# Down projection of 64 experts in full float32 from raw weights, with split weights kept for gate and up only

### What is the reference?

```python
def reference(x, Wqkv, Wout, gate_w, gate_proj_w, up_proj_w, down_proj_w, c, wmod):
    # x (2,512,256); 16 heads of 128; 64 experts of width 96, top 8; all float32
    sa, ca, ga, sb, cb, gb = (silu(c) @ wmod) in six parts of 256 per batch
    ga, gb = sign * maximum(abs, 0.25) of each
    h = layernorm(x) * (1 + ca) + sa
    x = x + ga * attention(h, Wqkv, Wout)
    h = layernorm(x) * (1 + cb) + sb
    # the feed-forward part, per token:
    routing_weights, selected = top_k(h @ gate_w, 8); routing_weights = softmax(routing_weights)
    gate = h @ gate_proj_w[e]; up = h @ up_proj_w[e]           # (256 -> 96) for each selected e
    out = sum over selected e of weight[e] * ((silu(gate) * up) @ down_proj_w[e])   # 96 -> 256
    return x + gb * out
```

### Which lines change?

The down projection is one plain float32 matmul for each of the three 128-row tiles of a group, of a single float32 copy of the transposed hidden with the raw down weights; its six split matmuls with the high and three with the low hidden part go, and so do the split of the down weights (ScalarE and GpSimd) and the low part of the transposed hidden (VectorE). Gate and up weights are loaded apart from the down weights, the first into eight raw buffers and the second into ten buffers of their own, four of them there during attention. Five split slots take the place of four; group 3 is split during attention, and group 4 is the one that waits for the attention's end.

```diff
--- before.py
+++ after.py
-PARTS = 3
+PARTS, PAIRED = 3, 2
 PAIR = GH * DIM
-RAW, SPLIT = 8, 4
-RAW_EARLY = 2
+EARLY, SPLIT = 4, 5
+RAW, RAW_EARLY = 8, 2
+DOWNS = 10
...
-        we_hi = [sb(ctx, f"we_hi{i}", [P, PARTS, PART], F32R) for i in range(SPLIT)]
-        we_lo = [sb(ctx, f"we_lo{i}", [P, PARTS, PART], F32R) for i in range(SPLIT)]
-        raw = [sb(ctx, f"raw{i}", [P, PARTS, PART]) for i in range(RAW_EARLY)]
+        we_hi = [sb(ctx, f"we_hi{i}", [P, PAIRED, PART], F32R) for i in range(SPLIT)]
+        we_lo = [sb(ctx, f"we_lo{i}", [P, PAIRED, PART], F32R) for i in range(SPLIT)]
+        raw = [sb(ctx, f"raw{i}", [P, PAIRED, PART]) for i in range(RAW_EARLY)]
+        down_w = [sb(ctx, f"down_w{i}", [P, PART]) for i in range(EARLY)]
...
-        wo_hi = [spare_hi[:, i * PAIR:(i + 1) * PAIR] for i in range(2)]
+        wo_hi = [spare_hi[:, 0:PAIR], sb(ctx, "wo_hi1", [P, PAIR], F32R)[:]]
         wo_lo = [spare_lo[:, 0:PAIR], sb(ctx, "wo_lo1", [P, PAIR], F32R)[:]]
-        o_hi, o_lo = spare_lo[:, PAIR:PAIR + GH * P], spare_lo[:, PAIR + GH * P:PAIR + 2 * GH * P]
+        o_hi, o_lo = spare_hi[:, PAIR:PAIR + GH * P], spare_lo[:, PAIR:PAIR + GH * P]
...
-        raw += [sb(ctx, f"raw{i}", [P, PARTS, PART]) for i in range(RAW_EARLY, RAW)]
+        raw += [sb(ctx, f"raw{i}", [P, PAIRED, PART]) for i in range(RAW_EARLY, RAW)]
+        down_w += [sb(ctx, f"down_w{i}", [P, PART]) for i in range(EARLY, DOWNS)]
...
-        ht_hi = [sb(ctx, f"ht_hi{i}", [P, FT, P], F32R) for i in range(2)]
-        ht_lo = [sb(ctx, f"ht_lo{i}", [P, FT, P], F32R) for i in range(2)]
+        hidden_t = [sb(ctx, f"hidden_t{i}", [P, FT, P]) for i in range(2)]
...
-            return n % RAW_EARLY if n < SPLIT else (n - SPLIT + RAW_EARLY) % RAW
+            return n % RAW_EARLY if n < EARLY else (n - EARLY + RAW_EARLY) % RAW
...
-            def load_experts(n):
+            def load_gate_up(n):
                 place = raw_place(n)
                 before = [m for m in range(n) if raw_place(m) == place]
                 if before:
 
-                    for part in range(PARTS):
+                    for part in range(PAIRED):
                         wait_lo(sp, before[-1], part)
-                elif place in (2, 3):
+                elif place in (2, 3, 4):
 
                     sp.wait_ge(qk_ready, DC * HG)
+                elif place in (5, 6, 7):
+
+                    sp.wait_ge(s_ready, HEADS)
+                    if place == 7:
+                        sp.wait_ge(v_ready, HG - 1)
+                        sp.wait_ge(wo_lo_done, HG - 1)
+                sp.dma_start(raw[place][:].rearrange("p a b -> p (a b)"),
+                             experts_in[n][:, 0:PAIRED * PART]).then_inc(raw_loaded[place], 16)
+
+            def load_down(n):
+                place = n % DOWNS
+                if n >= DOWNS:
+
+                    sp.wait_ge(down_done, n - DOWNS + 1)
                 elif place in (4, 5):
 
-                    sp.wait_ge(s_ready, HEADS)
-                    sp.wait_ge(o_done, HG - 1)
-                elif place >= RAW_EARLY:
-
-                    sp.wait_ge(o_done, HG)
-                sp.dma_start(raw[place][:].rearrange("p a b -> p (a b)"), experts_in[n]).then_inc(raw_loaded[place], 16)
+                    sp.wait_ge(v_ready, HG - 1)
+                    sp.wait_ge(wo_lo_done, HG - 1)
+                elif place >= EARLY:
+
+                    sp.wait_ge(v_half_ready, 2)
+                    sp.wait_ge(wo_lo_done, HG)
+                sp.dma_start(down_w[place][:], experts_in[n][:, PAIRED * PART:PARTS * PART]).then_inc(down_loaded[place], 16)
 
...
-            load_experts(0)
+            load_gate_up(0)
             load_wqk(2)
-            load_experts(1)
+            load_gate_up(1)
             load_wqk(3)
             load_wvo(2)
-            load_experts(2)
-            load_experts(3)
+            load_down(0)
+            load_gate_up(2)
+            load_down(1)
+            load_gate_up(3)
             load_wvo(3)
+            load_down(2)
+            load_down(3)
+
+            for n in range(EARLY, EARLY + 3):
+                load_gate_up(n)
 
             sp.wait_ge(pt_ready, GH * (HG - 1))
             load_wmod(wmod_b[:], SHIFT_B, GATE_B, wmod_b_loaded)
-            for n in range(SPLIT, EG):
-                load_experts(n)
+            for n in range(EARLY + 3, DOWNS):
+                load_gate_up(n)
+            load_down(4)
+            load_down(5)
+            for n in range(DOWNS, EG):
+                load_gate_up(n)
+                load_down(n - 4)
+            for n in range(EG - 4, EG):
+                load_down(n)
...
-                for part in range(PARTS):
+                for part in range(PAIRED):
                     low(g - 2, part, early_lo_done)
...
             low(2, GATE, early_lo_done)
+            output_low(HG - 1)
             low(2, UP, early_lo_done)
-            output_low(HG - 1)
-            low(2, DOWN, early_lo_done)
+            for part in range(PAIRED):
+                low(3, part, early_lo_done)
             layernorm_rstd(KT, KT + 1, 3)
-            for part in range(PARTS):
-                low(SPLIT - 1, part, early_lo_done)
-            for n in range(SPLIT, EG):
-                low(n, DOWN, late_lo_done)
 
...
-                    for part in range(PARTS):
+                    for part in range(PAIRED):
                         high(g, part)
                 if g == HG - 1:
 
                     output_high(g)
                     o_high(g - 1)
+                    for part in range(PAIRED):
+                        high(g, part)
                 if g == 0:
...
             act.wait_ge(o_done, HG)
-            for part in range(PARTS):
-                high(SPLIT - 1, part)
+            for part in range(PAIRED):
+                high(EARLY, part)
...
-            def ht_high(n):
+            def ht_copy(n):
                 act.wait_ge(ht_ready, n + 1)
                 if n >= 2:
 
                     act.wait_ge(down_done, n - 1)
-                nc.scalar.activation(ht_hi[n % 2][:].rearrange("p k t -> p (k t)"), ht_bank[n % 2][:, 0:GF],
-                                     ACT.Copy).then_inc(ht_hi_done, 1)
+                nc.scalar.activation(hidden_t[n % 2][:].rearrange("p k t -> p (k t)"), ht_bank[n % 2][:, 0:GF],
+                                     ACT.Copy).then_inc(ht_copied, 1)
 
...
             for n in range(EG + LAG_T):
                 if n >= LAG_T:
-                    ht_high(n - LAG_T)
+                    ht_copy(n - LAG_T)
                 if n < EG:
                     silu(n)
                 if n + SPLIT < EG:
                     high(n + SPLIT, GATE)
                     high(n + SPLIT, UP)
-                if SPLIT <= n < EG:
-                    high(n, DOWN)
 
...
-            def ht_low(n):
-                dve.wait_ge(ht_hi_done, n + 1)
-                nc.vector.tensor_tensor(ht_lo[n % 2][:].rearrange("p k t -> p (k t)"), ht_bank[n % 2][:, 0:GF],
-                                        ht_hi[n % 2][:].rearrange("p k t -> p (k t)").bitcast(F32),
-                                        ALU.subtract).then_inc(ht_lo_done, 1)
-
-            for n in range(EG + LAG_T):
-                if 1 <= n <= EG:
+            for n in range(EG + 1):
+                if n >= 1:
                     weigh(n - 1)
-                if SPLIT <= n + SPLIT - 1 < EG:
+                if n + SPLIT - 1 < EG:
                     low(n + SPLIT - 1, GATE)
-                if n >= LAG_T:
-                    ht_low(n - LAG_T)
-                if SPLIT <= n + SPLIT - 1 < EG:
                     low(n + SPLIT - 1, UP)
...
-                    pe.wait_ge(ht_lo_done, n - 1)
+                    pe.wait_ge(ht_copied, n - 1)
...
             def contract(n):
-                wait_lo(pe, n, DOWN)
-                pe.wait_ge(ht_hi_done, n + 1)
+                pe.wait_ge(down_loaded[n % DOWNS], 16 * (n // DOWNS + 1))
+                pe.wait_ge(ht_copied, n + 1)
                 for k in range(FT):
-                    cols = slice(k * DIM, (k + 1) * DIM)
-                    nc.tensor.matmul(down_bank[:, 0:DIM], ht_hi[n % 2][:, k, :], we_hi[n % SPLIT][:, DOWN, cols],
-                                     start=(n == 0 and k == 0), stop=False)
-                    nc.tensor.matmul(down_bank[:, 0:DIM], ht_hi[n % 2][:, k, :], we_lo[n % SPLIT][:, DOWN, cols], start=False, stop=False)
-                pe.wait_ge(ht_lo_done, n + 1)
-                for k in range(FT):
-                    cols = slice(k * DIM, (k + 1) * DIM)
-                    last = nc.tensor.matmul(down_bank[:, 0:DIM], ht_lo[n % 2][:, k, :], we_hi[n % SPLIT][:, DOWN, cols],
-                                            start=False, stop=(n == EG - 1 and k == FT - 1))
+                    last = nc.tensor.matmul(down_bank[:, 0:DIM], hidden_t[n % 2][:, k, :], down_w[n % DOWNS][:, k * DIM:(k + 1) * DIM],
```

(18 more changed lines are left out.)

### What did one profiled run look like?

The page is one execution under the profiler, slowest core; times in us unless marked ns, Lnnn a source line. Parts: engine busy times, 40 slices in busy tenths (PEclk is TensorE's granted clock), DMA queues, the critical chain, the costliest instruction groups (busy, mean ns, idle before and its releaser), DMA issues.

```text
span 176.5 us, 3278 instructions; the slowest of 8 cores (173.4 to 176.5 us)
## 1 busy us (share of the span) xinstructions
PE 155.4 (88%) x952; PEld 140.3 (80%) x952; DVE 108.6 (62%) x224; ACT 94.9 (54%) x166; POOL 87.6 (50%) x60
## 2 busy tenths in 40 slices
PE   6319999999999999999999939999987988859992
PEld 6309988788898889988988929999986877749992
DVE  0064254696136620775241486999999999998352
ACT  0131367665747663677541535999977666603450
POOL 1011038536797999956894192004564444454440
PEclk9955799999999999999999999999999999996999
DMA  1999999960033070079980699992299920000000
GB/s 16 42 339 358 317 317 346 341 235 4 0 74 163 4 240 29 0 263 276 328 351 8 205 296 309 311 401 89 73 369 270 284 83 0 0 0 4 0 0 30
DMA packets 5744, 29.89 MB, mean 169 GB/s; under 512 B 736, under 2 KB 1248, under 8 KB 3168
## 3 DMA queue, kind: packets, MB, share of 16 engines
q1 hardware_dynamic: 5728, 29.69, 52.8%
HBM read 29.56 MB, written 0.13 MB: 168 GB/s over the span
## 4 chain that ended last, share of the span: by engine, by line
PE 63%; DVE 14%; issue 8%; DMA 5%; ACT 5%; POOL 2%; SPq 0%; DVEq 0%; ACTq 0%; POOLq 0%
DMA wmod_scale_a<-scale_a 5%; PE bank L1063 4%; PE bank L893 4%; PE bank L1072 4%; PE bank L1064 4%; PE bank L845 4%; DVE we_lo L762 4%; PE bank L810 4%; PE bank L812 3%; PE bank L811 3%; PE bank L1083 3%; PE bank L913 3%; PE bank L919 3%; PE bank L912 3%; PE bank L861 3%
## 5 line engine op out<-in xcount | busy, mean ns | idle before, releaser
L346 POOL TENSOR_TENSOR we_lo<-raw,we_hi 128x768 fp32r<-128x768 f32 x24 | 45.8, 1922 | 40.0 <-ACT we_hi L459 40.0
L459 ACT ACTIVATE we_hi<-raw 128x768 fp32r<-128x768 f32 x48 | 37.5, 846 | 1.3 <-PE bank L967 1.3
L762 DVE TENSOR_TENSOR we_lo<-raw,we_hi 128x768 fp32r<-128x768 f32 x24 | 32.8, 1368 | 0.0
L1063 PE MATMUL bank<-we_hi,h_hi 128*128 128x384 f32 x64 | 23.2, 362 | 1.7 <-ACT h_hi L527 1.7
L1064 PE MATMUL bank<-we_lo,h_hi 128*128 128x384 f32 x64 | 21.8, 340 | 0.0
L325 POOL TENSOR_TENSOR probs<-probs,row_inv 128x512 f32<-128x512 f32 x16 | 16.5, 1041 | 10.2 <-DVE row_inv L605 10.1
L538 ACT ACTIVATE ht_hi<-bank 128x384 fp32r<-128x384 f32 x16 | 7.9, 494 | 21.7 <-PE bank L1083 21.7
L1072 PE MATMUL bank<-we_hi,h_lo 128*128 128x384 f32 x64 | 16.6, 342 | 0.0
L775 DVE SCALAR_TENSOR_TENSOR hidden<-bank,kept,silu_g 128x96 f32<-128x96 f32 x64 | 15.7, 305 | 1.4 <-ACT silu_g L546 1.4
L609 DVE TENSOR_TENSOR pt_lo<-bank,pt_hi 128x512 fp32r<-128x512 f32 x16 | 10.7, 687 | 7.6 <-ACT pt_hi L422 7.6
L414 ACT ACTIVATE probs<-bank,neg_max 128x512 f32<-128x512 f32 x16 | 11.0, 688 | 7.5 <-DVE neg_max L600 7.5
(11 more groups left out here) (124 smaller groups left out, 328.6 us busy)
## 6 DMA issues: line engine op xcount, KB each, us to landing
raw<-experts SPq DMA_DIRECT2D x16, 1152.0 KB, 11.7
wqk<-wqk SPq DMA_DIRECT2D x8, 512.0 KB, 10.3
wvo<-wvo SPq DMA_DIRECT2D x4, 1024.0 KB, 11.7
wmod_b<-wmod SPq DMA_DIRECT2D x1, 768.0 KB, 9.0
x_rest<-x SPq DMA_DIRECT2D x1, 384.0 KB, 9.7
wmod_scale_a<-scale_a SPq DMA_DIRECT2D x1, 256.0 KB, 9.1
wmod_shift_a<-wmod SPq DMA_DIRECT2D x1, 256.0 KB, 9.4
wmod_gate_a<-wmod SPq DMA_DIRECT2D x1, 256.0 KB, 7.1
```

Source lines behind the costliest of these rows:

```text
L346: nc.gpsimd.tensor_tensor(we_lo[n % SPLIT][:, part, :], raw[raw_place(n)][:, part, :], we_hi[n % SPLIT][:, part, :].bitcast(F32), ALU.subt ...
L459: nc.scalar.activation(we_hi[n % SPLIT][:, part, :], raw[raw_place(n)][:, part, :], ACT.Copy).then_inc(we_hi_done[part], 1)
L762: nc.vector.tensor_tensor(we_lo[n % SPLIT][:, part, :], raw[raw_place(n)][:, part, :], we_hi[n % SPLIT][:, part, :].bitcast(F32), ALU.subt ...
L1063: nc.tensor.matmul(bank_cols, h2_hi[:, c, :], we_hi[n % SPLIT][:, part, cols], start=(c == 0), stop=False)
```

### What were the times without the change?

| what | value |
|---|---|
| time, 3 runs | 177.79 us median (176.71 to 177.82) |
| span of the profiled execution, slowest core (the page gives no other time for it) | 176.5 us (cores 173.4 to 176.5) |
| TensorE (PE) busy | 155.4 us (88%) |
| VectorE (DVE) / ScalarE (ACT) / GpSimd (POOL) busy | 108.6 / 94.9 / 87.6 us |
| first expert matmul starts, last down matmul ends | 105.9 us, 173.3 us |
| PE / DVE busy in 60 to 100 us | 40.00 / 15.62 us |
| PE / DVE busy in 130 to 160 us | 24.01 / 30.00 us |
| granted TensorE clock at 20 to 150, 150 to 160, 160 to 170, 170 to 176.5 us | 1.00, 0.97, 0.86, 1.00 |
| share of the DMA engines busy at 100 to 120, 120 to 130, 130 to 140, 140 to 150 us | 0.99, 0.37, 1.00, 0.19 |
| VectorE's subtraction for a gate or up part, shortest / median / longest of 24 | 0.941 / 0.948 / 2.566 us |
| VectorE's four weighings of a group | 0.98 us |
| GpSimd's three subtractions for group 3 | 101.5 to 106.9 us |
| GpSimd waits for ScalarE's high weights in 105 to 174 us | 40.0 us, 12 times |

### What was expected?

With VectorE relieved, TensorE was to be the limit throughout the expert stage. The stage's 6.4 us, net of the added float32 passes, plus 2 us ahead of it made 8.4 us off 177.8: 169.4 us, between 166.8 and 173.0.

### What happened to the run time?

Faster: a run takes 4.8% less time than it did.

The changed kernel takes 169.06 us (median of 4 runs, 168.65 to 169.56) beside 177.79 us for the kernel before on the same chip. The ratio is 0.9524, with a 95% interval of 0.9481 to 0.9568: 4.8% faster. It was forecast at 169.4 us. Times and ratios in this document are of fast runs: now and then one die runs slower, as in a fourth run of the kernel before (189.32 us), and such runs are left out.

The account below looks back on a forecast made before the run.

Parts of the forecast that it names:

- The cost: Expert stage, TensorE: three float32 matmuls take about 1.3 us against 1.07, packed group 3.72 us, sixteen groups plus 3.7 us.
- The relief: Expert stage: VectorE needs about 2.8 us a group, under TensorE's 3.7; the stage becomes 61 us, 6.4 less.
- the two reliefs: Expert stage: VectorE loses its hidden subtraction (0.55 us a group), and its weight subtractions lose GpSimd's disturbance (2.35 against 0.95 us).
- The 172 to 174 us expected: Kernel before without VectorE's hidden subtraction: stage shortens by some 4 to 6 us, VectorE still sets the pace in its middle.
- some 2 us: Ahead of the expert stage: GpSimd's three group 3 subtractions move off the normalisation (1.82 us) and column addition (1.50 us).
- no starving: Weight loads: ten down buffers and earlier starts should keep the expert stage supplied.
- the opposite: Loads, 32 pieces in one queue, come late or block attention's weights, nothing is won: 181 us; slower given 0.03.
- The sum: Whole kernel: 6.4 us from the expert stage plus 2 us ahead of it, 8.4 us off 177.8.

### Why was the prediction right, and where two of its sizes were off?

**The outcome.** The change took the kernel from 177.8 to 169.1 us. The main cause is that VectorE no longer paces the expert stage. Before, its list for a group (four weighings, two weight subtractions, the subtraction for the transposed hidden) was disturbed by a GpSimd subtraction running beside it; the change removes both the last item of the list and GpSimd's subtraction. Putting both back into the changed kernel, and nothing else, took it to 175.8 us (0.9912 of the kernel before, against 0.9524), 6.9 us of the 8.5 us that the ratio gives as the gain, and its stage from 60.2 back to 67.0 us. The rest of the gain is a shorter way from attention into the stage.

**The cost, three float32 matmuls for nine split ones.** The prediction put the down projection at 1.3 us a group against 1.07 and the packed group at 3.72 us. The trace shows 1.29 us and a group every 3.72 us: right. The added 3.7 us over 16 groups are paid. When the kernel before was run without GpSimd's late subtractions, TensorE was packed with the cheaper down projection, and its stage from the first expert matmul to the last down matmul was 56.4 us on the cores with full clock, against 60.2 us for the changed kernel: 3.8 us. The Trainium skill, "FP8 and Floating Point Precision", TensorE Precision Notes, says that true float32 goes through the array four times; the trace agrees, since 1.29 / 3 = 0.43 us is 4 x 256 columns at 2.4 GHz.

**The relief.** The prediction said that VectorE would need 2.8 us a group against TensorE's 3.72 and TensorE would be the limit throughout, a stage 6.4 us shorter. Right: TensorE's stage is 60.2 us on all eight cores against 65.2 to 67.0 before, TensorE idles less than 0.1 us in it, and VectorE's 24 subtractions take 0.95 to 0.97 us instead of up to 2.57. On the slowest core of the profile the gain is 6.8 us. In it is a late dip of the granted clock, which the kernel before shows behind TensorE's waits on six cores (0.72 over 160 to 165 us on the slowest) and the changed kernel with its packed stage does not; it came back, 1.7 us of full clock on every core, when both subtractions were put back.

**What the prediction did not see: the two reliefs are not a sum.** It listed the subtraction that VectorE loses and the disturbance that goes. On cores with full clock, the kernel before took 67.0 us for the stage, without VectorE's hidden subtraction 60.1 us, and without GpSimd's late subtractions 56.4 us with TensorE packed. So GpSimd's disturbance was the larger brake, and the two overlap. In device time the two runs look alike, 170.5 and 170.4 us, because the slowest core of each had a dip of the clock at the head of the stage. VectorE's undisturbed list was 0.98 + 0.55 + 2 x 0.9 = 3.3 us, under TensorE's 3.49 even before. A disturbed one without the 0.55 us just kept TensorE's pace, until operations on the gates, themselves disturbed (1.9 and 2.1 us instead of 0.3 and 0.4), came on top and TensorE waited, 3.2 us in all. In the changed kernel, where TensorE's turn is 3.72 us, the disturbance costs nothing: with GpSimd's subtraction alone put back that kernel took 168.5 us. The 172 to 174 us expected for the run without the hidden subtraction failed for want of this.

**The way into the stage was under-sized.** The prediction gave "some 2 us" to the normalisation and the column addition running free of GpSimd. It measured 2.7 us (4.6 to 1.9 us from the gate row to the first expert matmul, on every core). With GpSimd's three subtractions put back behind rstd alone, the kernel took 172.7 us, 3.9 us more by the ratios (give or take 1.4 us). The second part of that, the clock, was in no term: with the long way in, the granted clock of TensorE fell to 0.5 (1.2 GHz) at the head of the stage on six of eight cores, and their stage took 61.5 to 62.7 us instead of 60.3. The kernel before had the same dip on six of eight cores, yet its stage was no longer there (65.2 to 66.9 us) than on the two without (67.0 us both), since VectorE set the pace behind it. So the dip was free before and would have cost 1.2 to 2.4 us once TensorE was the limit; with the shorter way in it did not occur.

**Loads and slots.** The prediction expected no starving, and priced the opposite at 181 us. TensorE shows no wait for weights in the changed stage. Nor did the old combined loads and four slots hold it: with them, and GpSimd's late subtractions left out, TensorE was packed too. With the splitting made one turn later, as four slots would force, the changed kernel took 168.6 us, so the slack of the fifth slot gives no speed in the stage. What the separate loads gave is therefore to be looked for in the way in, where the raw weights of group 3 arrive early enough for GpSimd to finish ahead of the normalisation; that was not isolated.

**The sum.** 6.4 + 2 = 8.4 us was forecast and 8.7 us measured between the medians. Both terms were slightly small (6.8 and 2.7 us on the profile's slowest core, 9.5 us together), and a 1.0 us later start of that core in its profiled execution, which lies ahead of everything changed, leaves the 8.5 us between the two spans: its first score matmul starts at 25.6 instead of 24.6 us, and attention takes 76.6 to 76.7 us on every core in both kernels. That the sum came closer than its terms is in part the luck of that start.

### What carries over to other kernels?

Before pricing a cheaper precision scheme by its matmuls alone, add up each side engine's list for one turn, disturbed and undisturbed, and compare it with TensorE's turn: here 0.23 us a turn more on TensorE bought off two items that together cost 6.9 us. Where two reliefs act on the same slack, do not add them; take one at a time away, and read the stage on cores with the same granted clock, because the time of the slowest core hid the difference between them. And when a stage is going to be bound by TensorE for the first time, look at the granted clock at its head, because a dip that another engine was hiding begins to cost.

### What did the runs show of the hardware?

A GpSimd operation on SBUF lengthens some VectorE operations beside it and leaves others alone, and the lengthened time is shown as busy, not as a wait. Subtractions with both inputs in SBUF went from 0.95 us to as much as 2.6 us; a 128x256 normalisation from 0.41 to 1.82, a four-column addition from 0.17 to 1.50, a 128x256 compare from 0.28 to 1.95 us. The weighing (0.98 us for four) and the hidden subtraction (0.54 to 0.56 us), each with one input in PSUM, never changed.

Which of the two waits is decided by which starts first. In the kernel before GpSimd's subtraction ran from 141.96 to 143.78 us; VectorE's, started at 142.24, ended at 144.59, 0.81 us behind it, nearly its whole undisturbed length. Where VectorE's started first, GpSimd's grew instead, here from 1.82 to 2.49 us:

```profile
121.57 0.95 DVE L762 TENSOR_TENSOR we_lo<-raw,we_hi 128x768 fp32r<-128x768 f32 x1
```

```profile
121.73 2.49 POOL L346 TENSOR_TENSOR we_lo<-raw,we_hi 128x768 fp32r<-128x768 f32 x1 [14.81 <-ACT we_hi L459]
```

The Trainium skill, "SBUF — State Buffer", Who interferes with whom, says that a VectorE instruction with two SBUF inputs contends with a GpSimd instruction that reads SBUF, that tensor_scalar can contend too, in its two-port modes, that an instruction with at most one SBUF input outside these modes does not, and that whichever issues first holds the shared ports for its whole instruction while the other is blocked. The rows above agree: the normalisation, the addition and the compare are tensor_scalar operations on SBUF.

The clock fell on a way in with little idleness. In the kernel before the timeline has TensorE idle 1.2 us before the transposes and 1.7 us before the first expert matmul, with 2-column matmuls and a gate row ahead. In the four profiles with this way in, the granted clock went to 0.5 at the head of the stage on 23 of 32 cores and stayed at 1.00 on the nine others; in the four profiles with the short way in, with gaps of at most 0.4 us, it stayed at 1.00 there on all 32.
